# Eight-core macaron block: x of FFN 1 turned on TensorE for tiles 3 to 15, stores on SP, six PSUM banks

## The diff under test

For tiles 3 to 15 TensorE turns xqb itself: 16 transposes against the identity, between the second and the third chunk of the tile before, into PSUM banks 6 and 7, from where ScalarE copies them to xqTb in two halves. Tiles 0 to 2 and 16 to 31 keep the DMA. The chunks from tile 2 on go round six banks, so each waits for the one six before it. The stores of y1b and ylnT move from the GpSimd queue to SP, ylnT's one tile later; the weight loads of the first heads wait for y1 of tile 2. The eight stores of the weight wq go with tiles 4 to 11 (before: 17 to 24). Smaller: load_stream(2) is issued earlier, and the first projections no longer wait for the last y1.

```diff
+def on_pe(t):
+    return 3 <= t < OWN
+def trx(t):
+    return 16 * sum(not on_pe(r) for r in range(t % 2, t + 1, 2))
+def ffn_bank(n):
+    return n if n < 8 else n % 6
...
+        trb = [bank(6).bitcast(BF16), bank(7).bitcast(BF16)]
...
-                    y.wait_ge(p_ffn, 4 * max(t - 2, 1) + 4)
+                    y.wait_ge(p_ffn, 4 * (t - 2) + 4)
...
+            def store_ylT(t):
+                y.wait_ge(l_tr[t % 2], 16 * (t // 2 + 1))
+                y.dma_start(s_ylT[t, :, :], ylnT[t % 2].ap().rearrange("p c n -> p (c n)")).then_inc(l_ylT[t % 2], 16)
+            def store_y1(t):
+                y.wait_ge(v_y1, 4 * t + 4)
+                y.dma_start(s_y1own[t, :, :], y1b[t % 2][:, :]).then_inc(l_y1st[t % 2], 16)
+            store_y1(0)
             for t in range(2, NT):
                 if t + 3 < NT:
                     load_x(t + 3)
-                if t + 1 < NT:
+                if t + 1 < NT and not on_pe(t + 1):
                     trans_x(t + 1)
+                if t - 1 < OWN:
+                    store_y1(t - 1)
                 if t == 2:
                     trans_y(0)
+                if t == 3:
+                    store_ylT(0)
+                if t >= 3:
+                    store_ylT(t - 2)
                 trans_y(t - 1)
-                if t >= 17 and t < 25:
-                    c = slice((t - 17) * 2, (t - 17) * 2 + 2)
-                    if t == 17:
+                if t >= 4 and t < 12:
+                    c = slice((t - 4) * 2, (t - 4) * 2 + 2)
+                    if t == 4:
                         y.wait_ge(v_wq, NIC)
                     y.dma_start(s_wq[c, :, :].rearrange("c p f -> p c f"), wq[:, c, :]).then_inc(l_wqst, 16)
                 if t == 26:
                     load_stream(0)
             load_stream(1)
+            load_stream(2)
+            store_ylT(NT - 2)
             trans_y(NT - 1)
+            store_ylT(NT - 1)
...
-            def store_y1(t):
-                if t < OWN:
-                    g.wait_ge(v_y1, 4 * t + 4)
-                    g.dma_start(s_y1own[t, :, :], y1b[t % 2][:, :]).then_inc(l_y1st[t % 2], 16)
-                g.wait_ge(l_tr[t % 2], 16 * (t // 2 + 1))
-                g.dma_start(s_ylT[t, :, :], ylnT[t % 2].ap().rearrange("p c n -> p (c n)")).then_inc(l_ylT[t % 2], 16)
-            for t in range(3):
-                store_y1(t)
+            g.wait_ge(v_y1, 12)
             for hg in range(NHG):
                 st = hg % 2
                 if hg == 1:
-                    for t in range(3, NT):
-                        store_y1(t)
...
             def ffn_chunk(t, oc):
                 n = 4 * t + oc
                 if oc == 0:
-                    e.wait_ge(l_trx[t % 2], 16 * (t // 2 + 1))
-                if n >= 8:
-                    e.wait_ge(v_y1, n - 7)
+                    if on_pe(t):
+                        e.wait_ge(a_tr, 2 * (t - 3) + 2)
+                    else:
+                        e.wait_ge(l_trx[t % 2], trx(t))
+                e.wait_ge(v_y1, n - 5)
                 for ic in range(NIC):
-                    mm = e.matmul(bank(n % 8), xqT_of(t)[:, ic, :], wq[:, ic, oc * 512:(oc + 1) * 512],
+                    mm = e.matmul(bank(ffn_bank(n)), xqT_of(t)[:, ic, :], wq[:, ic, oc * 512:(oc + 1) * 512],
                                   start=(ic == 0), stop=(ic == NIC - 1))
                 mm.then_inc(p_ffn, 1)
+            def turn_x(t):
+                e.wait_ge(a_xq, t + 1)
+                for hf in range(2):
+                    if t == 3:
+                        e.wait_ge(v_y1, 8)
+                    else:
+                        e.wait_ge(a_tr, 2 * (t - 4) + hf + 1)
+                    for kk in range(8):
+                        ic = hf * 8 + kk
+                        mm = e.transpose(trb[hf][:, kk * 128:(kk + 1) * 128],
+                                         xqb[t % 2][:, ic * 128:(ic + 1) * 128], identb[:, :])
+                    mm.then_inc(p_tr, 1)
...
             for t in range(2, NT):
-                for oc in range(4):
-                    ffn_chunk(t, oc)
+                ffn_chunk(t, 0)
+                ffn_chunk(t, 1)
+                if on_pe(t + 1):
+                    turn_x(t + 1)
+                ffn_chunk(t, 2)
+                ffn_chunk(t, 3)
...
-                    else:
-                        e.wait_ge(v_y1, 4 * NT - 1 + n)
...
-                    a.wait_ge(l_trx[t % 2], 16 * (t // 2))
+                    if on_pe(t - 2):
+                        a.wait_ge(p_tr, 2 * (t - 5) + 2)
+                    else:
+                        a.wait_ge(l_trx[t % 2], trx(t - 2))
                 a.activation(out=xqb[t % 2][:, :], in_=xmA[:, :], func=AF.Copy, bias=-MAGIC).then_inc(a_xq, 1)
+            def evac_x(t):
+                a.wait_ge(p_ffn, 4 * (t - 2) + 4)
+                for hf in range(2):
+                    a.wait_ge(p_tr, 2 * (t - 3) + hf + 1)
+                    a.copy(xqTb[t % 2][:, hf * 8:(hf + 1) * 8, :].rearrange("p c n -> p (c n)"), trb[hf]).then_inc(a_tr, 1)
...
                 yln_of(t - 1)
+                if on_pe(t + 1):
+                    evac_x(t + 1)
...
-                v.scalar_tensor_tensor(out=y1b[b][:, c], in0=bank((4 * t + oc) % 8), scalar=st_stb[t % 4][:, 0:1],
+                v.scalar_tensor_tensor(out=y1b[b][:, c], in0=bank(ffn_bank(4 * t + oc)), scalar=st_stb[t % 4][:, 0:1],
```

More of the change, by code:

```diff
@@ L150, in build @@
         a_xq = sem("a_xq")
+        a_tr = sem("a_tr")
         a_sq = sem("a_sq")
@@ L164, in build @@
         p_ffn = sem("p_ffn")
+        p_tr = sem("p_tr")
         p_u = sem("p_u")
@@ L356, in store_out @@
                 y.dma_start(y_out[t, :, :], ybuf[t % 5][:, :]).then_inc(l_out[t % 5], 16)
-            for m in range(2, 11):
+            for m in range(3, 11):
                 load_stream(m)
```

## The program it belongs to

```
def ffn(x, weight):
    w_scale = max(mean(abs(weight)), 1e-6)
    w_quant = clip(round(weight / w_scale), -1, 1)
    a_scale = clip(max(abs(x), axis=-1), 1e-8)
    x_quant = clip(round(x * (127 / a_scale)), -127, 127)
    return einsum('bsi,oi->bso', x_quant, w_quant) * (w_scale * a_scale / 127)

x = x + 0.5 * ffn(layernorm(x), weight)          # FFN 1; x is (4, 4096, 2048) f32
x = x + attention(layernorm(x), wq, wk, wv, wo)  # 16 heads of 128, causal
x = x + 0.5 * ffn(layernorm(x), weight)          # FFN 2
```

## Baseline

| what | before |
|---|---|
| median of 3 runs | 2775.13 us (2773.06 to 3208.94) |
| the profiled execution's own time | 2766.14 us |
| its span on the slowest core (core 3) | 2764.6 us |
| spans of the eight cores | 2736.5 to 2764.6 us |
| TensorE busy (matmuls) | 2582.1 us, 93% |
| VectorE busy | 1132.1 us, 41% |
| ScalarE busy | 1293.5 us, 47% |
| DMA queue q1 (hardware: SP and others) | 293.63 MB, 38.4% of 16 engines |
| DMA queue q0 (software: GpSimd) | 67.19 MB, 13.0% of 16 engines |
| idle time of TensorE before the matmuls of FFN 1 (L454) | 63.5 us, 61.5 of it until a DMA xqTb<-xqb ended |

### Profiler output for the unedited kernel

How to read it: one execution, slowest core, us unless ns; L and a number is a source line. 1 busy time by engine, 2 the same in 40 slices (tenths; PEclk the granted TensorE clock), 3 DMA queues, 4 the chain that set the end, 5 groups by cost and what they waited for, 6 DMA issues and landing times.

```text
span 2764.6 us, 52209 instructions; the slowest of 8 cores (2736.5 to 2764.6 us)
## 1 busy us (share of the span) xinstructions
PE 2582.1 (93%) x17090; PEld 1495.9 (54%) x17090; DVE 1132.1 (41%) x2495; ACT 1293.5 (47%) x1841; POOL 56.7 (2%) x81
## 2 busy tenths in 40 slices
PE   0868789999999999999999999999999989999999
PEld 0323334446666666666666666666666644444444
DVE  5846567743333233233233233233233223544443
ACT  4735445541155555555555555555555575111110
POOL 0000000000000000000000000000000000000000
PEclk9989999999999999999999999999999999999999
DMA  9499999967452352352352352352322194434332
GB/s 301 124 208 236 199 224 238 250 152 171 148 120 74 110 125 76 108 124 76 109 123 75 110 123 76 108 124 78 115 70 77 32 224 122 129 109 121 109 98 76
DMA packets 325254, 364.14 MB, mean 132 GB/s; under 512 B 204160, under 2 KB 269712, under 8 KB 312720
## 3 DMA queue, kind: packets, MB, share of 16 engines
q1 hardware_dynamic: 266144, 293.63, 38.4%
q0 software_dynamic: 58864, 67.19, 13.0%
HBM read 276.96 MB, written 67.11 MB: 124 GB/s over the span
## 4 chain that ended last, share of the span: by engine, by line
PE 81%; DMA 7%; DVE 5%; issue 3%; ACT 2%; SPq 1%; DVEq 0%; POOL 0%; ACTq 0%; POOLq 0%
PE ps L493 23%; PE ps L490 16%; PE ps L533 9%; PE ps L518 8%; PE ps L571 8%; PE ps L585 8%; PE ps L454 7%; DMA xqTb<-xqb 4%; ACT Pt L711 2%; PE ps L507 1%; DMA s_y1own<-y1b 1%; DMA stage<-wfT 1%; DVE st_am L767 1%; DVE bn L759 1%; DVE wq L844 1%
## 5 line engine op out<-in xcount | busy, mean ns | idle before, releaser
L711 ACT ACTIVATE Pt<-ps,negc 128x512 bf16<-128x512 f32 (+3 forms) x1280 | 784.3, 624 | 658.1 <-PE ps L518 647.2
L490 PE MATMUL ps<-wv_sl,ylstr 128*128 128x256 bf16 x4096 | 604.9, 273 | 0.0
L493 PE MATMUL ps<-ylstr,wk_sl 128*128 128x512 bf16 x2048 | 565.9, 379 | 0.0
L454 PE MATMUL ps<-wq,xqTb 128*128 128x512 bf16 x1920 | 436.1, 391 | 63.5 <-DMA xqTb<-xqb 61.5
L533 PE MATMUL ps<-Vh,Pt 128*128 128x129 bf16 x4352 | 460.8, 222 | 34.9 <-ACT Pt L711 10.8
L533 PEld LDWEIGHTS ps<-Vh,Pt 128*128 128x128 bf16 x4352 | 339.2, 98 | 225.1 <-issue 81.9
L518 PE MATMUL ps<-Qt,Kt 128*128 128x512 bf16 (+3 forms) x1280 | 448.3, 351 | 0.3
L490 PEld LDWEIGHTS ps<-wv_sl,ylstr 128*128 128x128 bf16 x4096 | 380.8, 98 | 92.0
L454 PEld LDWEIGHTS ps<-wq,xqTb 128*128 128x128 bf16 x1920 | 191.6, 100 | 308.0 <-issue 95.8
L493 PE MATMUL ps<-ylstr,wq_sl 128*128 128x512 bf16 x1024 | 286.9, 379 | 0.0
L493 PEld LDWEIGHTS ps<-ylstr,wk_sl 128*128 128x128 bf16 x2048 | 185.3, 98 | 149.4
(11 more groups left out here) (99 smaller groups left out, 1677.0 us busy)
## 6 DMA issues: line engine op xcount, KB each, us to landing
ylstr<-s_ylT SPq DMA_DIRECT2D x64, 2048.0 KB, 8.3
xbuf<-x SPq DMA_DIRECT2D x29, 1024.0 KB, 7.5
stage<-wfT SPq DMA_DIRECT2D x16, 1024.0 KB, 31.8
s_y1own<-y1b POOLq DMA_DIRECT2D x16, 1024.0 KB, 13.5
s_ylT<-ylnT POOLq DMA_DIRECT2D x32, 512.0 KB, 8.6
ybuf<-s_y1own SPq DMA_DIRECT2D x16, 1024.0 KB, 5.0
y_out<-ybuf SPq DMA_DIRECT2D x16, 1024.0 KB, 4.6
wk_sl<-wkT POOLq DMA_DIRECT2D x8, 1024.0 KB, 17.6
```

What stands on the lines that cost most here:

```text
L454: mm = e.matmul(bank(n % 8), xqT_of(t)[:, ic, :], wq[:, ic, oc * 512:(oc + 1) * 512], start=(ic == 0), stop=(ic == NIC - 1))
L490: mm = e.matmul(pbank[n % 2][:, 0:256], ylstr[m % 3][:, j, ic, :], wsl[st]["v"][:, ic, :], start=(ic == 0), stop=(ic == NIC - 1))
L493: mm = e.matmul(pbank[n % 2], wsl[st][kind][:, ic, j * 128:(j + 1) * 128], ylstr[m % 3][:, :, ic, :], start=(ic == 0), stop=(ic == NIC - 1))
L711: a.activation(out=Pt[g % 4][:, off:512], in_=Sps[g % 3][:, off:512], func=AF.Exp, bias=negc[hg % 2][:, dc:dc + 1]).then_inc(a_exp, 1)
```

## Timing with the edit

The edit saved 1.6% of the run time.

The changed kernel took 2721.3 us (median of 4, 2720.55 to 2721.74) against 2774.1 us before (median of 4): a ratio of 0.9838 with a 95% interval of 0.9809 to 0.9867, 1.6% or 45 us less. In the profiled execution (2720.55 us) the slowest core spans 2718.6 us, 46.0 us less than before, and the matmuls of FFN 1 run from 111.1 to 561.5 us: 450.4 us in place of 497.3 us, 46.9 us less. From the start of its last matmul to the end it is 2157.1 us, before 2157.2. So the whole gain lies in FFN 1, and the smaller changes behind it gave nothing that shows. The time is that of the slowest core, and before the cores were further apart: their mean span fell by 37 us, from 2752.1 to 2714.8 us.

The account below looks back on a forecast made before the run. TensorE, starved by DMA in FFN 1, was taken to set the end. Of 85 us lost, 20 + 12 + 5 + 8 + 5 = 50 us were kept or added, a gain of 35: 2740 us, between 2716 and 2766.

Parts of the forecast that it names:

- the starved TensorE: FFN 1: TensorE, starved by DMA, sets the end; it stood still 61.5 us behind the DMA transposes of x.
- the floor of 1920 matmuls: FFN 1: at 0.215 us each, the pace of a fully busy stretch at clock 1.00, 1920 matmuls need 412 us.
- the 85 us lost: FFN 1, 497.3 us against 412: 61.5 us of waits behind x transposes, most of the rest lower granted clock after pauses.
- 13 turns of 16 transposes: Tiles 3 to 15: 16 added turns per tile, paced at 98 ns each, 1.6 us per tile, 20 us in all.
- stop beside the weight slices: Store of y1 sat 34.17 us behind weight slices; on SP it still shares the engines with them, 12 us kept.
- start: first turn waits for tile 1's y1: Start of FFN 1: the first turn waits for all of tile 1's y1, some 5 us more.
- evacuations on ScalarE: Two per turned tile, expected covered by two chunks of 3.4 us between the turn and the tile's first matmul.
- tiles 16 on: From tile 16 on the DMA turns of x stay; 8 us of waits kept.
- low granted clock and what else is left: From tile 16 on, with the DMA turns staying: 5 us of low clock kept.
- the price of a turn: Turns on TensorE: paced by the 98 ns median of a weight load of that shape, giving 1.6 us per tile.
- the way the prediction saw to end slower: Evacuations behind layer norm's output and y transposes sharing a queue with stores; all 61.5 us of waits stay, 2800 us.

## Looking back

### Why the prediction was right, and where its terms were off

**The cause.** FFN 1 was held up by DMA, not by TensorE's own work. On the slowest core TensorE stood 61.5 us behind x turned by DMA, and after the change no wait is put down to x; on the other cores at most 7.1 us are left of 41.1 to 66.0 us. The turns on TensorE alone, with the stores left where they were, took the kernel to 0.9897 of before (28 us); the stores of y1b and ylnT on SP with early wq stores, x still turned by DMA, took it to 0.9932 (19 us); both together to 0.9838 (45 us). With both, the wq stores moved back late changed nothing (0.9838 again). The prediction named the starved TensorE as what sets the end and forecast 2740 us between 2716 and 2766; 2721.3 us lies in that range, on its fast side. The mechanism was right; the sizes were off, most of them towards too small a gain.

**The sum.** It took 412 us as the floor of 1920 matmuls, kept 50 us of the 85 us lost above it, and so forecast a gain of 35 us. Measured, 450.4 - 412 = 38 us stayed. Term by term:

| term | forecast, us | measured, us |
|---|---|---|
| 13 turns of 16 transposes | 20 | 13 x 0.89 = 11.6 |
| stop beside the weight slices | 12 | 5.3 |
| start: first turn waits for tile 1's y1 | 5 | 1.7 |
| evacuations on ScalarE | 0 (held to be covered) | 3.2, the first one |
| tiles 16 on | 8, behind x | 5.9, behind y1b and x at once |
| low granted clock and what else is left | 5 | 38.4 - 27.7 = 10.7 |

So the waits fell by 45 us, from 61.5 to 16.1 us, the turns cost 11.6 us, and the rest above the floor fell by 13 us, from 23.8 to 10.7 us. Of these 10.7 us some 7.7 us are matmuls that ran slower after four pauses (32 of them took 8.70 to 9.84 us there, 7.07 us elsewhere; the granted clock of the stretches of 50 us around them is 0.93 to 0.97), where the sum had 5 us. Another 2.3 us are the floor itself: 64 matmuls pass in 13.81 us, so 1920 need 414.3 us. Terms too high by 20.5 us and terms too low by 8.9 us offset each other in part; so far the nearness of the sum is luck.

**The most mis-sized step** is the price of a turn: the prediction paced it by the 98 ns that a weight load of that shape lasts. The loads of the turns last 98 ns too, and their matmuls 219 ns:

```profile
L498 PEld LDWEIGHTS ps<-identb,xqb x208: 95/98/98, 121.5 to 312.1; 128*128 128x128 bf16 x104
L498 PE MATMUL ps<-identb,xqb x208: 216/219/219, 121.5 to 312.1; 128*128 128x128 bf16 x104
```

Yet 16 transposes pass in 0.89 us, 56 ns each: the duration of a record is not the interval between two. The Trainium skill, "TensorE: Matmul & The Clock Gate", Part 4: PE-mode transpose, gives some 275 ns as the duration of such a transpose inside a kernel; taken as the price of each, it would make an estimate of 4.4 us for a tile's 16. In this trace the record is shorter, 219 ns, and all 16 take 0.89 us.

**The stores.** The prediction gave their move only a part of one stop (34.17 us of chain, 12 us kept). Two effects were traced. The first is that stop. With the turns on TensorE and the stores left on the GpSimd queue, one store of y1b, issued behind the weight slices, took 31.79 us to land and stopped TensorE for 14.6 us; with the stores on SP the slices start earlier (136 us for 152) and the stop was 5.3 us, behind a late load of x. That the store waited for the slices shows in the landings: in all three kernels that have it behind them in the GpSimd queue it landed 2.4 to 2.6 us after the last slice (before: 197.7 us for 195.2). From SP, a store issued at 155.2 us amid the slices landed after 16.5 us, some 10 us ahead of the last slice. The second effect is x from tile 16 on. With the wq stores early, TensorE waited for x there between 7.6 and 16.8 us, by core, with the stores on the GpSimd queue and between 0 and 7.1 us with them on SP. Why an x turn lands late beside a GpSimd store was not isolated. The Trainium skill, "DMA: Bandwidth & Descriptors", Issuing engines are not separate DMA queues, says that the DMAs of all issuing engines interleave on the same 16 DMA engines, so that issuing from several saves only the time to issue. Here the runs differ: the same bytes, issued from SP, were worth 1.1% on top of the turns with the wq stores early (0.9838 after 0.9944, intervals clear of each other) and 0.6% with them late (0.9838 after 0.9897, intervals that overlap). The order in a queue is the part of this that the landings show.

**ScalarE**, the way the prediction saw to end slower, at 2800 us: the evacuations behind y transposes in one shared queue. It did not come. One evacuation held TensorE, at the start, for 3.2 us; from 209 to 499 us no wait is left.

**The limit that came next.** From tile 16 on the prediction expected waits for x, from three short ones of 7.8 us in all before. What came is one stop of 5.85 us, ahead of tile 28, with two causes. VectorE falls behind: its round from one y1b to the same of the next tile is 14.37 us (460.90, 475.27, 489.63), some 2 us of it spent waiting for ScalarE, and TensorE's is 13.81 us; the y1b that TensorE needed was done at 504.8 us (VectorE's line below). But x of tile 28 came no earlier: its turn, issued at 493.8 us behind a 2 MB load for the projections (ylstr, issued at 490.5 us), took 10.9 us and landed at 504.7 us (the SP queue's lines, and its landing among the transfers issued from 490 to 500 us):

```profile
504.00 0.77 DVE y1b L852 x2
```

```profile
490.49 1.03 SPq L313 DMA_DIRECT2D ylstr<-s_ylT  x1
...
493.78 8.88 SPq L291 DMA_TRANSPOSE xqTb<-xqb  x1
```

```profile
xqTb<-xqb SPq DMA_TRANSPOSE x1, 10.9
```

On three other cores the stop at this place, 6.3 to 7.1 us, is put down to x. So eight banks for the late tiles alone would hardly save it; that was not run. With the wq stores late, 6.7 us of waits for x came in place of the one for y1b, and the time did not change. In the own tiles TensorE's round with the turn is 14.70 us, just above VectorE's, which argues (it was not run) that a cheaper turn would gain no more than 0.33 us per tile there.

### What to carry to other kernels

Where an engine waits for a DMA of about its own period (here a median of 15.9 us to land for a tile of 13.8 us), moving that work onto the waiting engine can pay, if its true interval there is small: 13 turns of 0.89 us, 11.6 us in all, against 53.7 us of waits in those tiles. Price it by the interval between instructions in a stream, not by the duration of one. Look also at what a critical store stands behind in its own queue: one store behind three weight slices stopped TensorE for 14.6 us here. And when a stop is put down to one releaser, look whether another landed with it: ahead of tile 28 y1b and x came within 0.1 us of each other.

### What the hardware showed beyond that

A transpose of 128x128 bf16 took 56 ns of TensorE in a stream, and the granted clock stayed at 1.00 from 250 to 300 us with the turns between the matmuls. Between 320 and 560 us the DMA turns of x landed in a median of 5.3 us with the stores on SP and those of wq over, 9.7 us with the wq stores beside them, 7.7 us with the stores on the GpSimd queue and those of wq over, and 10.5 us in the kernel before, which has both; one beside a GpSimd store of y1b took 19.64 us.
